# Attention: one staging transfer to DRAM, stacks read in four pieces, and another order of products and evictions

### What is the reference?

```python
def _L0_xattn_ref(queries, keys, values, mask, Wq, bq, Wk, bk, Wv, bv, Wo, bo):
    q = split_heads(queries @ Wq + bq)
    k = split_heads(keys @ Wk + bk)
    v = split_heads(values @ Wv + bv)
    scores = jnp.einsum('bhqd,bhkd->bhqk', q, k) / jnp.sqrt(jnp.float32(HD))
    scores = jnp.where(mask, jnp.float32(-1000000000000000.0), scores)
    attn = jax.nn.softmax(scores, axis=-1)
    ctx = jnp.einsum('bhqk,bhkd->bhqd', attn, v)
    ctx = ctx.transpose(0, 2, 1, 3).reshape(b, sq, d)
    return ctx @ Wo + bo
...
x = x + jnp.tanh(g_xattn[0]) * _L0_xattn_ref(_layernorm(x, axis=-1), ctx_1024, ctx_1024, mask, ...)
```

### What was edited?

The staging pair becomes one buffer of two halves and goes to DRAM once, hi and lo, in one transfer; the DRAM array keeps two blocks for each of q and k instead of three. A head's stacks are read in four transfers, where two carry 64 rows (q's upper half read twice; k's hi and lo) and two carry 32. SyncE sends a head's rows of maxima always ahead of a staging write. The products of v3 and q2 change places, the evictions of q2 and k2 move from slots 9 and 11 to 7 and 10, v3's from 7 to 9, the banks A, B, C are renamed in turn, and STAGED follows.

```diff
-        stage = halves("stage", [P, T])
+        both = sb("stage", [P, 2, T], F32R)
+        stage = both[:, 0], both[:, 1]
...
-        stacks = nc.dram_tensor("a_stacks", (2, 2, BLK, P, T), F32, kind="Internal").ap()
+        stacks = nc.dram_tensor("a_stacks", (2, 2, 2, P, T), F32, kind="Internal").ap()
...
-            3: [("v", 2, B, 2, 6)], 4: [("v", 2, B, 6, 10)], 5: [("v", 2, B, 10, ALL), ("v", 3, A, 0, 7)],
-            6: [("v", 3, A, 7, ALL), ("sums", 3, B)], 7: [("q", 2, C, 0, 9)], 8: [("q", 2, C, 9, ALL), ("k", 2, A, 0, 6)],
+            3: [("v", 2, B, 2, 6)], 4: [("v", 2, B, 6, 10)], 5: [("v", 2, B, 10, ALL), ("q", 2, C, 0, 7)],
+            6: [("q", 2, C, 7, ALL), ("sums", 3, A)], 7: [("v", 3, B, 0, 9)], 8: [("v", 3, B, 9, ALL), ("k", 2, A, 0, 6)],
...
         ON_ACT = {
...
-            6: [("v", 2, B)], 7: [("v", 3, A)], 9: [("q", 2, C), ("halve", 3)], 11: [("k", 2, A)],
-            13: [("q", 3, B)], 14: [("norm", 1)], 15: [("norm", 2)], 16: [("k", 3, A), ("norm", 3)], 17: [("xt", 1, B)],
+            6: [("v", 2, B)], 7: [("q", 2, C)], 9: [("v", 3, B), ("halve", 3)], 10: [("k", 2, A)],
+            13: [("q", 3, C)], 14: [("norm", 1)], 15: [("norm", 2)], 16: [("k", 3, B), ("norm", 3)], 17: [("xt", 1, C)],
...
         ON_DVE = {
-            0: [("scale", 2), ("k", 1, B)], 7: [("invert", 3, B)], 8: [("scale", 3), ("stats", 1)], 9: [("q", 2, C)],
-            10: [("stats", 2)], 11: [("k", 2, A)], 12: [("stats", 3)], 13: [("q", 3, B)], 15: [("invert", 0, B), ("wo", 0, C)],
+            0: [("scale", 2), ("k", 1, A)], 7: [("invert", 3, A), ("q", 2, C)], 8: [("scale", 3), ("stats", 1)],
+            10: [("k", 2, A), ("stats", 2)], 12: [("stats", 3)], 13: [("q", 3, C)], 15: [("invert", 0, C), ("wo", 0, A)],
...
-        STAGED = {4: ("q", 2), 5: ("k", 2), 6: ("q", 3), 7: ("k", 3), 12: ("q", 0), 13: ("k", 0), 14: ("q", 1), 15: ("k", 1)}
+        STAGED = {0: ("k", 1), 3: ("q", 2), 4: ("k", 2), 6: ("q", 3), 8: ("k", 3), 11: ("q", 0), 13: ("k", 0), 14: ("q", 1)}
...
-                    wait_apart(sp, stacked[j], 32 * (n_group(n, g) - 2))
-                to = stacks[g % 2, is_k]
-                twice = to[0:BLK:2] if is_k else to[0:2]
-                sp.dma_start(twice.rearrange("b p t -> p b t"),
-                             stage[0][:].bitcast(F32).unsqueeze(1).to_broadcast([P, 2, T])).then_inc(staged, 16)
-                sp.dma_start(to[1 if is_k else 2], stage[1][:].bitcast(F32)).then_inc(staged, 16)
+                    wait_apart(sp, stacked[j], 64 * (n_group(n, g) - 2))
+                sp.dma_start(stacks[g % 2, is_k].rearrange("b p t -> p b t"), both[:].bitcast(F32)).then_inc(staged, 16)
...
-                sp.dma_start(q_stack[:MROW, j].bitcast(F32), stacks[g % 2, 0, :, head]).then_inc(stacked[j], 16)
-                sp.dma_start(k_stack[:MROW, j].bitcast(F32), stacks[g % 2, 1, :, head]).then_inc(stacked[j], 16)
+                q, k = stacks[g % 2, 0, :, head], stacks[g % 2, 1, :, head]
+                sp.dma_start(q_stack[:2 * HD, j].bitcast(F32), q[0:1].to_broadcast([2, HD, T])).then_inc(stacked[j], 16)
+                sp.dma_start(k_stack[:2 * HD, j].bitcast(F32), k).then_inc(stacked[j], 16)
+                sp.dma_start(q_stack[2 * HD:MROW, j].bitcast(F32), q[1]).then_inc(stacked[j], 16)
+                sp.dma_start(k_stack[2 * HD:MROW, j].bitcast(F32), k[0]).then_inc(stacked[j], 16)
...
-                    if cur and h % G == G - 1:
+                    if cur:
                         maxima_rows(i, h)
                     if h in STAGED:
...
-                    if cur and h % G < G - 1:
-                        maxima_rows(i, h)
```

More of the change, by code:

```diff
@@ L182, in attention_phase @@
             0: [("v", 0, C, 4, ALL)], 1: [("v", 1, A, 0, 7)], 2: [("v", 1, A, 7, ALL), ("v", 2, B, 0, 2)],
-            3: [("v", 2, B, 2, 6)], 4: [("v", 2, B, 6, 10)], 5: [("v", 2, B, 10, ALL), ("v", 3, A, 0, 7)],
-            6: [("v", 3, A, 7, ALL), ("sums", 3, B)], 7: [("q", 2, C, 0, 9)], 8: [("q", 2, C, 9, ALL), ("k", 2, A, 0, 6)],
-            9: [("k", 2, A, 6, ALL)], 10: [("q", 3, B, 0, 6)], 11: [("q", 3, B, 6, 9)],
-            12: [("q", 3, B, 9, ALL), ("k", 3, A, 0, 2)], 13: [("wo", 0, C, 0, 9)],
@@ L187, in attention_phase @@
[L187 to L192, removed]
@@ L193, in attention_phase @@
-            26: [("wo", 3, A, 9, ALL), ("k", 0, B, 0, 7)], 27: [("k", 0, B, 7, ALL)], 28: [("q", 1, A, 0, 5)],
-            29: [("q", 1, A, 5, ALL), ("k", 1, B, 0, 2)], 30: [("k", 1, B, 2, 7)],
-            31: [("k", 1, B, 7, ALL), ("sums", 2, A), ("v", 0, C, 0, 4)],
+            3: [("v", 2, B, 2, 6)], 4: [("v", 2, B, 6, 10)], 5: [("v", 2, B, 10, ALL), ("q", 2, C, 0, 7)],
+            6: [("q", 2, C, 7, ALL), ("sums", 3, A)], 7: [("v", 3, B, 0, 9)], 8: [("v", 3, B, 9, ALL), ("k", 2, A, 0, 6)],
@@ new lines, in attention_phase @@
+            9: [("k", 2, A, 6, ALL)], 10: [("q", 3, C, 0, 6)], 11: [("q", 3, C, 6, 9)],
+            12: [("q", 3, C, 9, ALL), ("k", 3, B, 0, 2)], 13: [("wo", 0, A, 0, 9)],
+            14: [("wo", 0, A, 9, ALL), ("k", 3, B, 2, 4), ("sums", 0, C)], 15: [("k", 3, B, 4, ALL)],
+            16: [("xt", 1, C), ("wo", 1, A, 0, 6)], 17: [("wo", 1, A, 6, 10), ("xt", 2, B)],
+            18: [("wo", 1, A, 10, ALL), ("xt", 3, C)], 19: [("wo", 2, B, 0, 5), ("ct", 1, C)],
+            20: [("wo", 2, B, 5, 7), ("ct", 2, A)], 21: [("wo", 2, B, 7, 9), ("xt", 0, C)],
@@ L196, in attention_phase @@
+            22: [("ct", 3, A), ("wo", 2, B, 9, ALL), ("q", 0, C, 0, 2)], 23: [("q", 0, C, 2, 8)],
+            24: [("sums", 1, B), ("ct", 0, A), ("q", 0, C, 8, ALL)], 25: [("wo", 3, B, 0, 9)],
+            26: [("wo", 3, B, 9, ALL), ("k", 0, C, 0, 7)], 27: [("k", 0, C, 7, ALL)], 28: [("q", 1, B, 0, 5)],
+            29: [("q", 1, B, 5, ALL), ("k", 1, A, 0, 2)], 30: [("k", 1, A, 2, 7)],
+            31: [("k", 1, A, 7, ALL), ("sums", 2, B), ("v", 0, C, 0, 4)],
         }
         ON_ACT = {
-            0: [("k", 1, B)], 3: [("halve", 2)], 4: [("v", 0, C), ("v", 1, A)],
@@ L200, in attention_phase @@
-            6: [("v", 2, B)], 7: [("v", 3, A)], 9: [("q", 2, C), ("halve", 3)], 11: [("k", 2, A)],
-            13: [("q", 3, B)], 14: [("norm", 1)], 15: [("norm", 2)], 16: [("k", 3, A), ("norm", 3)], 17: [("xt", 1, B)],
-            18: [("xt", 2, A)], 19: [("xt", 3, B)], 20: [("ct", 1, B)], 21: [("ct", 2, C), ("norm", 0)], 22: [("xt", 0, B)],
-            23: [("ct", 3, C)], 25: [("ct", 0, C), ("q", 0, B)], 28: [("k", 0, B), ("halve", 0)], 29: [("halve", 1)],
-            30: [("q", 1, A)], 31: [("mask", 0)],
+            0: [("k", 1, A)], 3: [("halve", 2)], 4: [("v", 0, C), ("v", 1, A)],
@@ new lines, in attention_phase @@
+            6: [("v", 2, B)], 7: [("q", 2, C)], 9: [("v", 3, B), ("halve", 3)], 10: [("k", 2, A)],
+            13: [("q", 3, C)], 14: [("norm", 1)], 15: [("norm", 2)], 16: [("k", 3, B), ("norm", 3)], 17: [("xt", 1, C)],
+            18: [("xt", 2, B)], 19: [("xt", 3, C)], 20: [("ct", 1, C)], 21: [("ct", 2, A), ("norm", 0)], 22: [("xt", 0, C)],
+            23: [("ct", 3, A)], 25: [("ct", 0, A), ("q", 0, C)], 28: [("k", 0, C), ("halve", 0)], 29: [("halve", 1)],
+            30: [("q", 1, B)], 31: [("mask", 0)],
@@ L208, in attention_phase @@
         ON_DVE = {
-            0: [("scale", 2), ("k", 1, B)], 7: [("invert", 3, B)], 8: [("scale", 3), ("stats", 1)], 9: [("q", 2, C)],
-            10: [("stats", 2)], 11: [("k", 2, A)], 12: [("stats", 3)], 13: [("q", 3, B)], 15: [("invert", 0, B), ("wo", 0, C)],
[L211 to L214, removed]
+            0: [("scale", 2), ("k", 1, A)], 7: [("invert", 3, A), ("q", 2, C)], 8: [("scale", 3), ("stats", 1)],
+            10: [("k", 2, A), ("stats", 2)], 12: [("stats", 3)], 13: [("q", 3, C)], 15: [("invert", 0, C), ("wo", 0, A)],
+            16: [("k", 3, B)], 17: [("scale", 0), ("xt", 1, C)], 18: [("xt", 2, B)],
+            19: [("xt", 3, C), ("wo", 1, A), ("stats", 0)], 20: [("ct", 1, C)], 21: [("ct", 2, A)], 22: [("xt", 0, C)],
+            23: [("ct", 3, A), ("wo", 2, B)], 24: [("invert", 1, B)], 25: [("ct", 0, A), ("q", 0, C), ("scale", 1)],
+            27: [("wo", 3, B)], 28: [("k", 0, C)], 30: [("q", 1, B)], 31: [("invert", 2, B)],
         }
@@ L296, in stack_head @@
                 if j == 0:
-                    wait_apart(sp, staged, 32 * n_qk(n, g, 1))
+                    wait_apart(sp, staged, 16 * n_qk(n, g, 1))
                 wait_apart(sp, st_full, n_tile(n, h, TT - 1) - TT * G)
                 head = slice(j * HD, (j + 1) * HD)
-                sp.dma_start(q_stack[:MROW, j].bitcast(F32), stacks[g % 2, 0, :, head]).then_inc(stacked[j], 16)
-                sp.dma_start(k_stack[:MROW, j].bitcast(F32), stacks[g % 2, 1, :, head]).then_inc(stacked[j], 16)
+                q, k = stacks[g % 2, 0, :, head], stacks[g % 2, 1, :, head]
[3 more added lines that the diff above has]
+                sp.dma_start(k_stack[2 * HD:MROW, j].bitcast(F32), k[0]).then_inc(stacked[j], 16)
             def maxima_rows(n, h):
```

(14 more changed lines are left out.)

### What did one profiled run look like?

The page is one execution under the profiler, slowest core; times in us unless marked ns, Lnnn a source line. Parts: engine busy times, 40 slices in busy tenths (PEclk is TensorE's granted clock), DMA queues, the critical chain, the costliest instruction groups (busy, mean ns, idle before and its releaser), DMA issues. The chain is left out here.

```text
span 3183.1 us, 49320 instructions
## 1 busy us (share of the span) xinstructions
PE 2808.7 (88%) x12728; PEld 1970.0 (62%) x12728; DVE 1874.7 (59%) x4122; ACT 1977.1 (62%) x3417; POOL 1438.2 (45%) x1403
## 2 busy tenths in 40 slices
PE   5888888888888888888888888885699999999999
PEld 4555555555555555555555555553588888888887
DVE  3656556565565656565565655652666666765664
ACT  3666666666666666666666666763565655655654
POOL 2466665766656556565665655655201011011010
PEclk7899999999999999999899999987899999999999
DMA  4333333333333334333343333421432332323322
GB/s 155 111 130 133 131 127 122 130 136 131 128 119 126 132 123 143 114 131 135 115 150 115 132 128 122 144 106 45 141 114 84 132 106 96 127 93 130 107 81 78
DMA packets 174456, 382.27 MB, mean 120 GB/s; under 512 B 20352, under 2 KB 22400, under 8 KB 174144
## 3 DMA queue, kind: packets, MB, share of 16 engines
q1 hardware_dynamic: 153296, 312.62, 27.2%
q0 software_dynamic: 20976, 67.92, 6.6%
HBM read 245.21 MB, written 134.22 MB: 119 GB/s over the span
## 5 line engine op out<-in xcount | busy, mean ns | idle before, releaser
L773 DVE CUSTOM_DVE_ANT_0 a_unused<-a_psS,a_maskb 128x512 bf16<-128x512 f32 x1024 | 664.7, 686 | 396.3 <-PE a_psS L483 344.0
L655 ACT ACTIVATE a_pT<-a_psX 128x512 f32<-128x512 f32 x1024 | 556.0, 597 | 367.5 <-PE a_psX L493 359.1
L661 ACT ACTIVATE a_psX<-a_maskT 128x512 f32<-128x512 uint8 x1024 | 576.7, 609 | 0.0
L483 PE MATMUL a_psS<-a_k_stack,a_q_stack 96*128 96x512 f32 x1024 | 405.3, 473 | 141.2 <-DMA a_k_stack<-a_stacks 132.8
L416 POOL TENSOR_TENSOR a_psumP<-a_pT 128x512 f32<-128x512 f32 x256 | 329.0, 1285 | 333.4 <-PE a_lin L531 310.5
L493 PE MATMUL a_psX<-a_q_stack,a_k_stack 98*128 98x512 f32 x1024 | 364.6, 433 | 125.9 <-DMA a_q_stack<-a_nm_rows 67.7
L483 PEld LDWEIGHTS a_psS<-a_k_stack,a_q_stack 96*128 96x128 f32 x1024 | 284.3, 315 | 269.0 <-issue 189.7
L419 POOL TENSOR_TENSOR a_psumP<-a_psumP,a_pT 128x512 f32<-128x512 f32 x256 | 329.1, 1286 | 136.0 <-ACT a_pT L655 125.2
L421 POOL TENSOR_TENSOR a_psumP<-a_psumP,a_pT 128x512 f32<-128x512 f32 x256 | 327.8, 1280 | 20.1
L493 PEld LDWEIGHTS a_psX<-a_q_stack,a_k_stack 98*128 98x128 f32 x1024 | 200.3, 201 | 198.9 <-issue 97.0
L521 PE MATMUL a_psC<-a_pT,a_v 128*32 128x512 f32 x2048 | 287.3, 685 | 1.0 <-issue 0.2
(11 more groups left out here) (166 smaller groups left out, 5476.2 us busy)
## 6 DMA issues: line engine op xcount, KB each, us to landing
a_stacks<-a_stage_hi SPq DMA_DIRECT2D x128, 512.0 KB, 3.2
f_raw<-in_L_ffn_W SPq DMA_DIRECT2D x128, 512.0 KB, 5.8
a_q_stack<-a_stacks SPq DMA_DIRECT2D x256, 192.0 KB
a_k_stack<-a_stacks SPq DMA_DIRECT2D x256, 192.0 KB
a_stacks<-a_stage_lo SPq DMA_DIRECT2D x128, 256.0 KB, 6.3
a_tile<-in_x POOLq DMA_DIRECT2D x80, 256.0 KB, 4.4
a_tile<-in_ctx POOLq DMA_DIRECT2D x64, 256.0 KB, 5.5
f_base<-x SPq DMA_DIRECT2D x16, 1024.0 KB, 5.6
```

Source lines behind the costliest of these rows:

```text
L483: nc.tensor.matmul(psS[:, qt % 2], queries[:, qt], k_stack[:MROW, j], start=True, stop=True).then_inc(s_full, 1)
L655: nc.scalar.activation(pT[:, j, kt], psX[:, kt % 2], ACT.Exp).then_inc(exp_done, 1)
L661: nc.scalar.activation(psX[:, kt % 2], maskT[:, kt], ACT.Copy, scale=MASKED).then_inc(seeded, 1)
L773: nc.vector.tensor_tensor_reduce(unused[:, qt % 2], psS[:, qt % 2], maskb[:, qt], -1.0, 3e38, ALU.add, ALU.min, nmax[:, qt:qt + 1]).then_i ...
```

### What were the times without the change?

| | before |
|---|---|
| median of 3 runs | 3213.29 us (3205.52 to 3215.44) |
| the profiled execution, its time | 3184.68 us |
| its span | 3183.1 us |
| TensorE busy | 2808.7 us, 88% |
| ScalarE, VectorE busy | 1977.1 us, 1874.7 us |
| moved by DMA | 382.27 MB |
| write of the upper half (512 KB), issue to landing | 3.2 us, median |
| write of the lower half (256 KB), issue to landing | 6.3 us, median |
| stack reads | 192 KB each, two for a head |

### What happened to the run time?

The kernel now needs 3.0% less time.

The kernel after takes 3118.36 us (median; 3112.22 to 3119.95), the kernel before on the same chip 3214.36 us (3205.52 to 3215.74). The ratio is 0.9703, with a 95% interval of 0.9681 to 0.9726: 3.0% faster.

A forecast was written before the change was run, and what follows sets the result against it. In attention TensorE idles 17.6 us of each 133.3 us batch, partly in waits on three chains; feed-forward stays. Gains of 6 minus a charge of 3 us a batch, 48 over 16 batches, take 3213 to 3165 us, range 3090 to 3250.

The forecast's parts named there:

- the price of ScalarE's wait: ScalarE's wait until the staging pair reaches DRAM, 15.2 us a batch, was credited with a gain of 2 us a batch.
- the cap: Of ScalarE's 136.9 us staging wait, TensorE sees at most its 30.6 us wait for seeds, 3.4 a batch.
- Rows of maxima ahead of the write: On SyncE, rows no longer stand behind a write and its wait; 3 us a batch gained of TensorE's 4.2 us wait.
- The four reads: Each head's stack loads: four issues about 2.3 us instead of 1.45, last piece 0.5 to 0.9 later; 3 us a batch charged.
- The write that lands 2 us sooner: Staging write to DRAM: a quarter megabyte less of 768 KB, one issue fewer; lands perhaps 2 us sooner than 6.3 us.
- Plain matrix work that starts sooner: In the attention batches, plain matrix work starts sooner, for a gain of 1 us a batch.
- The other side: Later piece paid in full, ScalarE wait hidden anyhow: 101 us more, less 50 for maxima, about 3264 us; slower 0.26.

### Why was the prediction right in direction and half the size?

The kernel was forecast 48 us faster, at 3165 us with 3090 to 3250 as range; it came out at 3118 us, 96 us faster (ratio 0.9703, interval 0.9681 to 0.9726).

**Main cause.** The change moves q2's eviction from slot 9 to 7 and k2's from 11 to 10 (q2 and k2 are the q and k of heads 8 to 11), so that the three stagings q2, k2, q3 stand three slots apart instead of two. One staging pair serves them all, and a trip through it (both evictions, the write, its landing) takes 11.4 us before and 11.3 us after. With two slots between, ScalarE stood 5.29 us in front of k2, TensorE then 3.11 us for want of seeds (the mask that ScalarE writes into a bank before TensorE adds scores to it). In a kernel with the old transfers, the rows of maxima first and the new tables, only these evictions and their two writes were put back, to slots 9 and 11: it went from 0.9710 to 0.9906 of the time before. That is 2.0%, some 60 of the 96 us, and the gaps of some 3 us in front of TensorE's seeded banks, none with the new tables, were back once a batch. Most of the rest, 30 us, comes from the order on SyncE (below).

**The step that failed** was the price of ScalarE's wait. The prediction saw the wait (136.9 us in nine batches) and expected the new distance to cut it, but capped its effect by TensorE's listed wait for seeds, 3.4 us a batch, and booked 2 us. The runs put it at 2.0% of 3200 us over 16 batches, about 4 us a batch. Two things were missing. First, nearly all of the listed wait went, 30.6 to 3.5 us, as it was one gap of 3.1 to 3.3 us in every batch; and with the rows of maxima first alone it had grown to 44.2 us. Second, the cap missed what follows a stall: TensorE's granted clock was 1.00 in the sixteen products of values ahead of it and 0.50 behind, and those products took 3.64 us instead of 1.92. 3.11 us idle and 1.72 us of slower products make 4.8 us at this one place, none of the second part in any list of waits. Over 13 batches the kernel with the evictions put back was 2.5 us a batch longer by idle time and 1.2 us by busy time for the same products, so the idle time is the larger part. The Trainium skill, page "TensorE: Matmul & The Clock Gate", Part 1, says that a gate passes only half of the array's clock pulses unless recent activity has opened it; by that, the trace agrees (0.50 behind the stall, 1.00 in the same stretch of the kernel after). The Trainium skill, the same page, section "HAM oscillation", describes the same loss behind waits for DMA; here the wait ahead of it was for another engine, which itself waited for a DMA.

**Rows of maxima ahead of the write: mechanism right, 3 us a batch booked, 1.9 measured.** TensorE's wait for the rows, 37.6 us in nine batches, vanished, but with this order alone the kernel took 3169.96 us against 3200.11: 30 us less, 1.9 a batch. The rest was given back at the next waits: ScalarE's for the staging pair rose from 136.9 to 159.2 us, TensorE's for seeds from 30.6 to 44.2 and for stack loads from 70.5 to 82.0 us.

**The four reads: charged too much, and by this the forecast fell short.** I counted 2.3 us of issues a head and 3 us a batch of cost. The issues took 0.57, 0.54, 0.43 and 0.42 us, 1.96 in all, so the last piece is issued 1.7 us behind the first, where the second of two was 0.8 us behind it. TensorE's wait for stack loads did rise, from 70.5 to 80.7 us in nine batches with the new transfers alone, 1.1 us a batch, yet that kernel was 12 us faster (0.9964, interval 0.9950 to 0.9978). The smaller write must have paid for it, but the two were not tried apart. Once the distances were right, the transfers were worth nothing that could be measured (0.9703 with, 0.9710 without).

**The write that lands 2 us sooner** came 1.0 us sooner in the whole change (5.3 against 6.3 us), and little of that is its size. The new transfers took off 0.2 to 0.3 us in each pair of kernels that differ by them alone (6.3 to 6.0, 5.1 to 4.8, 5.5 to 5.3). The order on SyncE alone brought the old write from 6.3 to 5.1 us; why is not shown.

**Plain matrix work that starts sooner**, 1 us a batch, was not borne out as a gain by any view. TensorE's wait for context tiles rose instead, from 3.1 to 34.0 us in nine batches. That is not the quicker loop's doing, as it was 30.6 us with the evictions of q2 and k2 put back; its cause stays open.

**The other side** of the forecast, 3264 us with ScalarE's wait hidden and the later pieces paid in full, failed on both conditions: ScalarE's wait was not hidden, and the later pieces were not paid in full.

**The sum.** Booked were 2 + 3 + 1 = 6 us a batch, less the charge of 3. The runs gave about 4 for the distances, 1.9 for the rows and nothing measurable for the transfers, 6.0 in all. That the booked gains add up to what was gained is luck, as two were too high and one too low; the shortfall of the forecast is the charge that did not come.

### What carries over to other kernels?

A buffer that makes a round trip through DRAM has a period of its own; lay its uses out by it (11.4 us here, so three slots of about 4.1 us and not two) before shortening the trip: a third less to write at each staging, with the four reads it needs, bought 12 us, and moving two evictions by one and two slots bought 60. Price a stall by what it starves and by the clock behind it, not by its line in the list of waits. With the new slots and the old places of the writes ScalarE waited 104.4 us in nine batches, with the new places too 78.1 us, and the two kernels took 0.9724 and 0.9710 of the time; 26 us of wait made no difference there. With the evictions of q2 and k2 put back it waited 123.7 us, 19 more than 104.4, and the kernel took 0.9906. And when a wait is removed alone, look at the next one in its chain: the freed engine arrived earlier at a pair that was still busy.

### What was not expected of the hardware?

- Behind an idle time of 3.11 us within otherwise full work, TensorE's granted clock was halved: 0.96 in the four microseconds of the stall, 0.50 in the next four; sixteen products went from 1.92 to 3.64 us. In the kernel after this no longer happens at k2 (1.00), but there is a low stretch left at the start of a batch, behind shorter gaps of 2.17 us (for a stack load) and 1.40 us (for VectorE's maxima), neither of them for seeds. ScalarE stands there in front of k1, still two slots behind q1; its line comes first, TensorE's stretch second:

```profile
1084.27 0.69 ACT L699 ACTIVATE a_stage<-a_lin,a_bk_c 128x512 fp32r<-128x512 f32 x1 [5.26 <-DMA a_stacks<-a_stage]
```
```profile
1088.00:1092.00 4.00, 4.00 (x18) 3.36 (x18) 2.91 (x7) 3.23 (x6) 3.88 (x5) 0.57 0.68 231
```

  Whether k1's wait causes the two gaps is not shown, and k1 at three slots was not tried.
- The time to issue a transfer went by its form, not its size, in these traces: 0.38 us for the 512 KB write, about 0.42 us for a 64 KB read of 32 rows, 0.75 us for a 192 KB read of three blocks, and 0.57 us for each of the two rows of maxima with 2 KB (1.13 us together).
